# Forgetting attention: the key gates enter the row maxima by a VectorE addition instead of by picking matmuls

### What is the reference?

```python
log_fgate = jax.nn.log_sigmoid(x @ Wf + bf)
cum = jnp.transpose(jnp.cumsum(log_fgate, axis=1), (0, 2, 1))
scores = jnp.einsum('bhtd,bhsd->bhts', qh, kh) * scale
scores = scores + cum[:, :, :, None] - cum[:, :, None, :]
scores = jnp.where(causal, scores, -jnp.inf)
attn = jax.nn.softmax(scores, axis=-1)
out = jnp.einsum('bhts,bhsd->bhtd', attn, vh)
```

### What was edited?

The cumulative gates are also written to DRAM in fp32 (`ncum`), and per unit the rows of its two heads are loaded into all 128 partitions (`NB`, 512 KB in SBUF, two buffers). The picking matmuls and their constant are gone. In place of one reduction per tile for both heads, VectorE runs one `tensor_tensor_reduce` per tile and head, which adds `NB` to the scores in PSUM and takes the maximum. The maxima are kept with their own sign, so the bf16 parts are now formed with `scalar_tensor_tensor`. On SyncE the load of `NB` stands behind a wait for the maxima of the unit two before, and ahead of the loads of `rb`.

```diff
@@ forget_gates
+                sp.wait_ge(s.cum, 1)
+                sp.dma_start(ncum_dram, cum[:, :]).then_inc(held.kept, 16)
...
@@ forget_units
+    LOWEST = -3.0e38
...
-        nm = st.sb("nm", [P, NT, 2])
+        top = st.sb("top", [P, NT, 2])
+        NB = [st.sb(f"nb{k}", [P, 2, T]) for k in range(2)]
...
@@ sync
+                sp.wait_ge(held.kept, 16)
...
                             sp.dma_start(CR[u % 3][64 * h:64 * h + KF, :], ncum_rows[row, :, :]).then_inc(crs[u % 3], 16)
+                        row = HEADS_A * n + 2 * g
+                        sp.wait_ge(s.red, seen(u - 1, 2 * NT))
+                        sp.dma_start(NB[u % 2][:, :, :], ncum_dram[row:row + 2, :].rearrange("(o h) t -> o h t", o=1).broadcast_to([P, 2, T])).then_inc(nbs[u % 2], 16)
                         sp.wait_ge(s.put, 16 * (u // WIN + 1))
...
@@ tensor
                 def maximum(u, blocks):
-                    cr = CR[u % 3]
...
-                    for t, at in blocks:
-                        for h in range(2):
-                            pe.matmul(mps[:, h, at:at + (t + 1) * P], w.pick[head(h), :], cr[head(h), 0:(t + 1) * P], start=False, stop=False)
...
-                        pe.wait_ge(s.red, seen(b + 1, 4))
+                        pe.wait_ge(s.red, seen(b + 1, 2 * NT))
...
-                        pe.wait_ge(crs[m % 3], 32 * (m // 3 + 1))
...
-                        pe.wait_ge(s.red, 4 * m + 1)
+                        pe.wait_ge(s.red, 2 * NT * m + 2)
                         maximum(m, ((0, 0), (2, P)))
...
-                        pe.wait_ge(s.red, 4 * m + 3)
+                        pe.wait_ge(s.red, 2 * NT * m + 6)
                         maximum(m, ((1, 0),))
...
@@ vector
+                def greatest(u, t, at):
+
+                    cols = (t + 1) * P
+                    for h in range(2):
+                        sums = mps[:, h, at:at + cols]
+                        dve.tensor_tensor_reduce(sums, sums, NB[u % 2][:, h, 0:cols], 1.0, LOWEST, ALU.add, ALU.max, top[:, t, h:h + 1]).then_inc(s.red, 1)
...
+                dve.wait_ge(held.kept, 16)
...
-                        dve.tensor_reduce(nm[:, 1, :], mps[:, :, 0:2 * P], AX_X, ALU.max, negate=True).then_inc(s.red, 1)
-                        dve.wait_ge(s.red, 4 * b + 4)
+                        greatest(b, 1, 0)
+                        dve.wait_ge(s.red, 2 * NT * (b + 1))
                         dve.wait_ge(s.rt, b)
-                        dve.tensor_copy(MHL[:, :, :, 3], nm[:, :, :]).then_inc(s.hi, 1)
+                        dve.scalar_tensor_tensor(MHL[:, :, :, 3], top[:, :, :], -2.0, top[:, :, :], ALU.mult, ALU.add).then_inc(s.hi, 1)
                         dve.wait_ge(s.hi, b + 1)
-                        dve.tensor_tensor(MHL[:, :, :, 4], nm[:, :, :], MHL[:, :, :, 3], ALU.subtract).then_inc(s.ml, 1)
+                        dve.scalar_tensor_tensor(MHL[:, :, :, 4], top[:, :, :], -1.0, MHL[:, :, :, 3], ALU.mult, ALU.subtract).then_inc(s.ml, 1)
...
-                        dve.tensor_reduce(nm[:, 3, :], mps[:, :, :], AX_X, ALU.max, negate=True).then_inc(s.red, 1)
+                        dve.wait_ge(nbs[m % 2], 16 * (m // 2 + 1))
+                        greatest(m, 3, 0)
...
-                        dve.tensor_reduce(nm[:, 0, :], mps[:, :, 0:P], AX_X, ALU.max, negate=True).then_inc(s.red, 1)
-                        dve.tensor_reduce(nm[:, 2, :], mps[:, :, P:T], AX_X, ALU.max, negate=True).then_inc(s.red, 1)
+                        greatest(m, 0, 0)
+                        greatest(m, 2, P)
```

More of the change, by code:

```diff
@@ L37 @@
 EARLY = ("vecs", "wk0", "wq0", "wv0", "wo0T", "outT", "alog", "ffnT", "ident", "center", "ones_mean", "rowsel")
-LATER = ("rowgain", "win", "wx", "wbc", "wdt", "wout", "neg", "wf", "selq", "selk", "selo", "seld", "pick", "eye2", "mask2", "past2", "identb", "qk1", "v1",
+LATER = ("rowgain", "win", "wx", "wbc", "wdt", "wout", "neg", "wf", "selq", "selk", "selo", "seld", "eye2", "mask2", "past2", "identb", "qk1", "v1",
          "bqk", "cos", "sin", "ones_dh")
@@ L1223, in forgetting_attention_stages, with forget_gates @@
 def forgetting_attention_stages(nc, w, X, XN):
+    ncum_dram = nc.dram_tensor("ncum", (P, T), F32, kind="Internal").ap()
     ncum_rows = nc.dram_tensor("ncum_rows", (P, KF, T), BF16, kind="Internal").ap()
     with Stage(nc, "fa") as outer:
-        loaded, stored = outer.sems("loaded stored")
+        loaded, stored, kept = outer.sems("loaded stored kept")
         held = named(
             wp=outer.sb("wp", [P, GA, 4, P]), wo=outer.sb("wo", [P, GA, P]), vec=outer.sb("vec", [P, GA, 3 + 2 * TAPS]), nc=outer.sb("nc", [P, KF, T], BF16), cr=[outer.sb(f"cr{k}", [P, T], BF16) for k in range(3)], mhl=outer.sb("mhl", [P, NT, 2, DH_A], BF16),
-            loaded=loaded, stored=stored,
+            loaded=loaded, stored=stored, kept=kept,
         )
-        forget_gates(nc, w, XN, ncum_rows, held)
-        forget_units(nc, w, X, XN, ncum_rows, held)
-def forget_gates(nc, w, XN, ncum_rows, held):
+        forget_gates(nc, w, XN, ncum_dram, ncum_rows, held)
+        forget_units(nc, w, X, XN, ncum_dram, ncum_rows, held)
+def forget_gates(nc, w, XN, ncum_dram, ncum_rows, held):
     with Stage(nc, "fg") as st:
@@ L1302, in _, with forget_units @@
                 dve.tensor_copy(NC[:, 2, :], r2[:, :]).then_inc(s.lo, 1)
-def forget_units(nc, w, X, XN, ncum_rows, held):
+def forget_units(nc, w, X, XN, ncum_dram, ncum_rows, held):
     U = B * GA
@@ L1371, in forget_units @@
         s = st.sems("set kp vp tapk tapv k1 k2 k3 v1 v2 v3 thk thv sk sv vt vc qp qc q2 kk sa so dsq msq mso fold bits ya yb yc yd y1 ye yf yg yh yi r rb ro0 ro1 put "
-                    "cr0 cr1 cr2 qn kn qm km mx red hi ml rt rr sc ex pv d1 d2 ds n2 nc gp tg sg gated og wo x")
+                    "cr0 cr1 cr2 nb0 nb1 qn kn qm km mx red hi ml rt rr sc ex pv d1 d2 ds n2 nc gp tg sg gated og wo x")
         crs = (s.cr0, s.cr1, s.cr2)
         ros = (s.ro0, s.ro1)
+        nbs = (s.nb0, s.nb1)
         def head(h):
@@ L1466, in _ @@
                 for k in range(2):
+                    sp.wait_ge(nbs[k], 16 * U // 2)
                     sp.wait_ge(ros[k], 32 * len(range(k, U, 2)))
@@ L2275, in hybrid_kernel @@
         for name in EARLY + LATER:
-            tile(name, BF16 if name in ("pick", "eye2", "mask2", "past2", "identb") else F32)
+            tile(name, BF16 if name in ("eye2", "mask2", "past2", "identb") else F32)
         for name, shape in (("u0", [P, P]), ("vo0", [P, P]), ("bias1", [P, 1]), ("gate", [P, FF]), ("up", [P, FF]), ("down", [P, KF, P]),
@@ L2322, in constants @@
     c["selq"], c["selk"], c["selo"] = sums, (0.25 * sums).astype(np.float32), outs
-    pick = np.zeros((P, P), np.float32)
-    pick[low < 3] = 1.0
-    c["pick"] = pick.astype(bf)
     hd = np.arange(P) // DH_B
```

### Where does the old version spend its time?

How to read it: one execution, slowest core, us unless ns; L and a number is a source line. 1 busy time by engine, 2 the same in 40 slices (tenths; PEclk the granted TensorE clock), 3 DMA queues, 4 the chain that set the end, 5 groups by cost and what they waited for, 6 DMA issues and landing times. The chain is left out here.

```text
span 2173.1 us, 36764 instructions
## 1 busy us (share of the span) xinstructions
PE 1839.4 (85%) x12003; PEld 885.4 (41%) x12003; DVE 1694.3 (78%) x2431; ACT 1356.1 (62%) x2314; POOL 1044.8 (48%) x1121
## 2 busy tenths in 40 slices
PE   5558886687886857999999999999999867789997
PEld 2123332543574412555555555555554423222222
DVE  5979996596347967888888888888887646798884
ACT  3547773444333435777777777777776534688984
POOL 0167773363005614666666666666666621431112
PEclk9779998699997978999999999999999988999998
DMA  3000000000000011121221222121121100422210
GB/s 96 0 15 0 0 0 0 1 1 1 0 0 0 1 55 33 42 62 62 62 62 62 62 62 58 57 58 59 62 61 62 46 20 16 101 76 56 60 45 39
DMA packets 71434, 84.49 MB, mean 39 GB/s; under 512 B 20544, under 2 KB 44032, under 8 KB 71168
## 3 DMA queue, kind: packets, MB, share of 16 engines
q1 hardware_dynamic: 69536, 81.69, 12.9%
q10 hardware_dynamic: 1728, 0.67, 0.1%
HBM read 71.95 MB, written 9.57 MB: 38 GB/s over the span
## 5 line engine op out<-in xcount | busy, mean ns | idle before, releaser
L1745 DVE SCALAR_TENSOR_TENSOR fu_kv<-fu_ps_kv,fa_vec,fu_kv 128x511 f32<-128x511 f32 (+2 forms) x384 | 286.0, 745 | 58.0 <-ACT fu_kv L1617 52.8
L1828 POOL TENSOR_TENSOR fu_ds<-fu_p 128x768 f32<-128x768 f32 x64 | 115.9, 1811 | 183.7 <-PE fu_ps_ss L1516 183.4
L2183 ACT ACTIVATE rt_p<-rt_ps_s 128x1024 f32<-128x1024 f32 x192 | 183.3, 1029 | 25.5 <-PE rt_ps_s L2114 25.5
L1476 PE MATMUL fu_ps_s<-fu_qn,fu_kn 64*128 64x512 f32 (+3 forms) x1024 | 190.0, 468 | 1.2 <-ACT fu_p L1676 0.8
L625 POOL TENSOR_TENSOR scan_hC<-scan_h,scan_c 128x1024 f32<-128x1024 f32 x64 | 150.9, 2358 | 71.5 <-DVE scan_h L601 71.5
L1617 ACT ACTIVATE fu_kv<-fu_ps_kv,fa_vec 128x512 f32<-128x512 f32 x128 | 88.3, 690 | 109.4 <-PE fu_ps_kv L1525 66.9
L1506 PE MATMUL fu_ps_n<-fu_p,fu_vt 128*64 128x512 f32 (+3 forms) x1024 | 151.9, 439 | 0.0
L601 DVE TENSOR_TENSOR_SCAN scan_h<-scan_dA,scan_ps_b 128x1024 f32<-128x1024 f32 x64 | 146.4, 2287 | 2.2
L524 PE MATMUL scan_ps_y<-scan_hC,w_ident 128*128 128x512 f32 x256 | 125.5, 613 | 26.4 <-POOL scan_hC L625 14.8
L2079 POOL TENSOR_SCALAR rt_d<-rt_d 128x1024 f32<-128x1024 f32 x32 | 35.0, 1094 | 182.7 <-DVE rt_d L2204 177.0
L1844 POOL TENSOR_TENSOR fu_kn<-fu_ks,fu_rb 128x512 f32<-128x512 f32 x64 | 81.5, 1274 | 74.2 <-DMA fu_rb<-rms_rows 74.2
(11 more groups left out here) (384 smaller groups left out, 5277.3 us busy)
## 6 DMA issues: line engine op xcount, KB each, us to landing
fu_rb<-rms_rows SPq DMA_DIRECT2D x256, 128.0 KB, 2.9
fu_ro<-rms_rows SPq DMA_DIRECT2D x128, 128.0 KB, 3.0
ra_stackq<-rope_parts SPq DMA_DIRECT2D x168, 32.0 KB
ra_stackk<-rope_parts SPq DMA_DIRECT2D x168, 32.0 KB
w_X<-in_xT SPq DMA_DIRECT2D x4, 512.0 KB, 7.8
fa_wp<-in_wp SPq DMA_DIRECT2D x8, 256.0 KB
fa_cr<-ncum_rows SPq DMA_DIRECT2D x128, 3.0 KB
rope_parts<-ra_hi SPq DMA_DIRECT2D x16, 128.0 KB, 2.5
```

What stands on the lines that cost most here:

```text
L1476: pe.matmul(sps[:, h, at:at + T - t * P], k[head(h), t * P:(t + 1) * P], q[head(h), t * P:T], start=(at == 0), stop=False)
L1745: dve.scalar_tensor_tensor(acc, kvps[:, at, 0:T - j], vec[:, a % GA, w:w + 1], acc, ALU.mult, ALU.add).then_inc(done, 1)
L1828: pool.tensor_tensor(DS[:, :, :], P0[p % 2][:, :, P:T], P13[:, :, 0:3 * P], ALU.add).then_inc(s.d1, 1)
L2183: act.activation(p[:, :, :], sps[unit(g, t, i) % RING][:, :, :], ACT.Exp, scale=DH_B ** -0.5).then_inc(s.exp, 1)
```

### How fast was the old version?

| | us |
|---|---|
| median of 3 runs (lowest to highest) | 2182.06 (2181.73 to 2183.76) |
| profiled execution, its own time | 2174.85 |
| its span in the profile | 2173.1 |
| TensorE busy over the span | 1839.4 (85%) |
| VectorE busy over the span | 1694.3 (78%) |
| ScalarE busy / GpSimd busy | 1356.1 (62%) / 1044.8 (48%) |

### Did it help?

Run time went up by 0.99%.

The kernel after takes 2199.97 us (median of 9 runs, 2189.77 to 2212.62) against 2180.9 us before (9 runs, 2169.97 to 2183.76): 19 us slower, a ratio of 1.0099 with a 95% interval of 1.0073 to 1.0126. Its profiled execution took 2207.31 us, its span is 2204.3 us. The two profiles lie further apart than the medians: 32.5 us, as the profile before was taken of a quick execution (2174.85 us) and this one of a long one.

The account below looks back on a forecast made before the run. TensorE looked like the limit (13.4 of 13.67 us a turn), tied with VectorE in a loop; loop growth of 6 to 13 us and load waits of 0 to 20 us were summed to about 8 us slower: 2190 us, 2155 to 2228.

Parts of the forecast that it names:

- The two engines are tied in a loop that ends at tile 1 of the maxima: Value projection to tile 1: VectorE's taps, reductions, K, OG, QN hold up TensorE, which waits 0.22 us every second turn.
- Of the picks' 35 us only the 0.11 us a turn of tile 1 counts, as the rest cancels: TensorE's eight removed matmuls save about 0.55 us a turn, 35 us in 64; only tile 1's part lies behind the last reductions.
- A reduction with an addition takes 0.15 to 0.27 us more per tile: VectorE's maxima: two operations take 1.37 us where one took 1219 ns; 0.3 to 0.5 us more for tiles 0 and 2.
- The 736 ns cast becomes an operation like the 196 ns one and gives back 0.5 us: VectorE's split of the maxima, head of the turn: about 0.5 us returned, shortening only the wait for the turned maxima.
- OG or QN may wait for the load, 0 to 20 us: The 512 KB load ahead of RB and RO may delay OG or QN every second turn, 0 to 20 us in all.
- Sum: about 8 us slower: Whole kernel: all gains and costs together, forecast at 2190 us; slower by over 0.2% given 0.55.
- The loop's growth: In the 32 turns where TensorE already waits, the loop grows by 0.2 to 0.4 us, 6 to 13 us in all.

Follow-up runs that it names:

- VectorE's part alone: Kernel after with the gates' buffer zeroed once, no load per unit and the picking matmuls kept, new split form included: 2203.44 us, ratio 1.0111 against before.

### Why the prediction had the side right and the size too small

The kernel was forecast at 2190 us, 8 to 9 us slower; it took 2199.97 us, 19 us slower (ratio 1.0099, 1.0073 to 1.0126). The main cause of the outcome: VectorE's operations with both inputs in SBUF, and its cast, don't run beside an operation of GpSimd's on 256 columns or more that is already running but wait until it ends, and the change puts more of these waits on the path, in two places of which, in the changed kernel, either is enough. Two counts between 990 and 1700 us show the waits. With the two operations that split the maxima in their new form on the kernel before, both ended 0.05 to 0.07 us behind a GpSimd operation in all 50 turns, where before the cast did in all 52 and the tensor_tensor in none; that edit alone took 2200.55 us (ratio 1.0093). And in the kernel after, the operation that writes OG, the gated output, took over 0.9 us in 23 of 51 turns, each time ending 0.54 to 0.55 us behind GpSimd's. With the gates' load put behind the loads RB (the rows that normalise queries and keys) and RO (those of the output) the kernel after took 2202.16 us; with the split of the maxima back in its old form (a cast and a tensor_tensor) 2203.59 us; with both, 2176.81 us, the time of the kernel before (ratio 0.9992). So the wait moves: it lands on OG (957 ns instead of 746) when the late RB shifts GpSimd's work, and on the split pair (1.56 us a turn instead of 0.93) when it doesn't. Behind it the eight reductions cost 0.52% when put alone on the kernel before, and the missing picking matmuls give back about 0.8%.

- "The two engines are tied in a loop that ends at tile 1 of the maxima": right. TensorE's wait there rose from 0.22 to 0.71 us in two single turns, and in all from 6.0 to 27.9 us between 900 and 1700 us.
- "Of the picks' 35 us only the 0.11 us a turn of tile 1 counts, as the rest cancels": wrong in size. The picking matmuls, put back into the kernel after over a constant of zeros, cost 18 to 23 us, so most of the 35 us counts; part of that can be a shift of the waits, as the split pair took 1.55 us a turn in that run instead of 0.87.
- "A reduction with an addition takes 0.15 to 0.27 us more per tile": right in kind, a little high. Tile 3 grew by 0.12 us, tiles 0 and 2 together by 0.28 us (1.21 to 1.49 us) where 0.3 to 0.5 us were booked. Alone on the kernel before, the eight reductions with the addition cost 11 us; eight plain ones 5 to 7 us.
- "The 736 ns cast becomes an operation like the 196 ns one and gives back 0.5 us": this step failed. Most of the 736 ns was no cost of a cast but a wait for GpSimd: a cast of the same shape took 184 ns at the least. The new pair waits twice where GpSimd runs one operation after another. Alone on the kernel before it cost 0.93% (0.67 to 1.18%), 20 to 24 us, where a gain had been booked.
- "OG or QN may wait for the load, 0 to 20 us": the size held for the load alone on the kernel before (0.34%, 4 to 7 us) and the way did not; and in the kernel after with the old split, the load's place ahead of RB was worth 27 us (2203.59 against 2176.81 us). OG's idle time ahead of RO's landing is 3.1 us in all. What the load and the wait in front of it did was delay RB, with it GpSimd, and so stretch OG itself.
- "Sum: about 8 us slower": doesn't follow from its terms. The loop's growth (6 to 13 us) and the wait for the load (0 to 20 us) add up to 6 to 33 us, with 19.5 us in the middle. That this middle is the measured 19 us is luck, as the split's cost and the way of the load are in neither term.

The traces agree with the Trainium skill, "GPSIMD Engine Reference", section "Key points", that GpSimd shares its SBUF interfaces with VectorE's instructions that have two SBUF inputs or run in a 2-port mode: the taps, which read PSUM and SBUF, never took over 752 ns between 1000 and 1700 us of any run, while OG, with two SBUF inputs, took 0.74 to 1.68 us. The Trainium skill, "SBUF — State Buffer", section "SBUF: two separate sides", calls the shared pair an exclusive lock, held for the whole instruction by whichever starts first; VectorE's ends at a fixed distance behind GpSimd's are what that would look like. The other way round the traces show less than a full block: a tensor_tensor of 0.19 us that started just ahead of GpSimd's operation left that one at 0.77 us instead of 0.73 us.

Some things stay open. The first ten turns grew by 13.5 us in the profiled execution (123.2 to 136.7 us between QN's starts), the fifty after them by only 0.24 us each. The place of the load bears on it: in single profiled executions those ten turns took 126.9 us with the load put behind and 124.8 us with the old split as well, against 131.4 us with the old split and the load ahead. TensorE's granted clock was 0.83 between 940 and 960 us, some of it at 1.2 GHz, where it was 1.00 before, and no run separates that from the waits that went ahead of it. The nine executions of the kernel after spread over 23 us, the shortest (2189.77 us) at a mean granted clock of 0.939 and the longest (2212.62 us) at 0.930. The clock isn't needed for a loss of this size: the kernel before with the new split took 2200.55 us at 0.936 to 0.939. Whether the lower clock adds to the loss or only follows from the waits isn't shown. And the parts don't add: load and VectorE's part alone come to 1.45%, together with the picks kept 1.84%.

### What carries over to other kernels?

A small VectorE operation whose mean is several times its shortest may be waiting for another engine, as the cast here did (736 ns in the mean, 184 ns at the least): look up what GpSimd runs at its end before booking its length as a gain or a cost. When an edit that should remove a wait changes nothing (2202.16 and 2203.59 us here, each alone), look whether the same wait has moved to the next operation of the kind, and take both away in one run (2176.81 us) before dropping the theory. Where a load and its wait are put into an in-order queue can matter through what stands behind them, even if nobody waits for the load itself.

### What did the runs show of the hardware?

A cast of 8 elements a partition, SBUF to SBUF, took between 184 and 1262 ns in the kernel before and up to 2104 ns in the other runs; before, all 52 casts between 990 and 1700 us ended 0.04 to 0.05 us after the GpSimd operation they started under. A product of two SBUF tiles of 128x512 took 0.74 to 0.80 us there, and in the kernel after 23 of 51 took over 0.9 us, each ending 0.54 to 0.55 us after GpSimd's. In the eleven kernels together, 449 operations of the split started over 0.01 us behind a GpSimd operation on 256 columns or more that had over 0.2 us left, and every one ended 0.04 to 0.06 us after it; 93 OG and QN did, and every one ended 0.54 to 0.55 us after it. The order at a tie decides: a VectorE operation that came 0.01 us ahead of GpSimd's ran in its 0.19 us and stretched GpSimd's by 0.04 us, one that came 0.02 us behind took 1.30 us. A `tensor_tensor_reduce` of 512 columns from PSUM and SBUF is a sum of 0.69 to 0.73 us and an accumulator read of 0.14 us whose end lies inside the next operation, so that a pair of heads takes 1.25 us where one reduction over both takes 1.13 us.
